# Third attention of a four-layer stack: a bias row through a 128-row product, weight splits moved on GpSimd, and the last products and their normalisation four blocks at a time

**Profiler page.** One profiled execution on the slowest core, in us unless ns is written; L12 is line 12 of the kernel. 1 busy time (PEld: TensorE's weight loads), 2 busy tenths in 40 slices (PEclk: granted clock), 3 DMA queues, 4 the chain that ended last, 5 costly groups with the idle time before them and its releaser, 6 DMA issues.

```text
span 710.1 us, 12871 instructions
## 1 busy us (share of the span) xinstructions
PE 604.5 (85%) x4255; PEld 502.9 (71%) x4255; DVE 398.9 (56%) x1301; ACT 327.7 (46%) x1042; POOL 171.6 (24%) x211
## 2 busy tenths in 40 slices
PE   4689999889789999987999887999998688875386
PEld 4457776769677877765998676899988455544386
DVE  4797888636656776685335646211134566686132
ACT  1267667720035554433433112533443699960264
POOL 6644353200120000112220303121200322234134
PEclk9899999989979999977999557999999799985599
DMA  7300000031099400000117000010100000000462
GB/s 221 80 1 2 2 1 1 1 119 37 9 219 210 73 1 1 1 1 0 32 45 216 15 1 0 31 31 30 59 16 0 1 1 1 1 1 30 124 191 82
DMA packets 33404, 33.55 MB, mean 47 GB/s; under 512 B 8128, under 2 KB 26940, under 8 KB 33349
## 3 DMA queue, kind: packets, MB, share of 16 engines
q1 hardware_dynamic: 31013, 29.17, 16.6%
q10 hardware_dynamic: 1472, 2.10, 1.0%
q0 software_dynamic: 864, 1.59, 0.6%
HBM read 22.54 MB, written 10.76 MB: 47 GB/s over the span
## 4 chain that ended last, share of the span: by engine, by line
PE 60%; DVE 19%; ACT 9%; POOL 4%; issue 4%; DMA 3%; SPq 1%; POOLq 0%; ACTq 0%; DVEq 0%
PE bank L1233 15%; PE bank L730 6%; ACT pr L964 4%; PE bank L767 4%; PE bank L705 4%; PE bank L1213 3%; PE bank L1214 3%; PE bank L1215 3%; PE bank L775 3%; PE bank L782 3%; DVE rope L842 3%; DVE xn L537 2%; DVE rope L845 2%; PE bank L713 2%; DVE stats L515 2%
## 5 line engine op out<-in xcount | busy, mean ns | idle before, releaser
L1391 DVE SCALAR_TENSOR_TENSOR x<-bank,r_cb,x 128x128 f32<-128x128 f32 x192 | 54.2, 344 | 115.2 <-PE bank L1233 114.8
L530 POOL TENSOR_TENSOR rstd<-ve,exponent 128x1 f32<-128x1 f32 (+1 forms) x56 | 34.6, 618 | 295.1 <-DVE ve L520 295.1
L964 ACT ACTIVATE pr<-sc,mx 128x77 f32<-128x77 f32 x256 | 88.4, 348 | 24.7 <-DVE mx L886 24.7
L974 ACT ACTIVATE pT<-bank 77x512 f32<-77x512 f32 x96 | 56.3, 587 | 36.2 <-PE bank L775 35.9
L775 PE MATMUL bank<-ident,pr 128*77 128x128 f32 x384 | 62.0, 287 | 5.7 <-DVE pr L866 5.5
L1300 ACT ACTIVATE hT<-bank,spare 128x512 f32<-128x512 f32 x64 | 43.1, 689 | 49.8 <-PE bank L1215 49.6
L775 PEld LDWEIGHTS bank<-ident,pr 128*77 128x77 f32 x384 | 48.3, 156 | 21.2 <-issue 17.4
L1233 PEld LDWEIGHTS bank<-we,hT 128*128 128x128 f32 x512 | 60.1, 193 | 1.9 <-DMA we<-in_L_experts 0.6
L1233 PE MATMUL bank<-we,hT 128*128 128x128 f32 x512 | 60.4, 276 | 0.4 <-DMA we<-in_L_experts 0.4
L1233 PEld LDWEIGHTS bank<-spare,hT 128*128 128x128 f32 x512 | 59.5, 192 | 1.2
L1233 PE MATMUL bank<-spare,hT 128*128 128x128 f32 x512 | 59.5, 275 | 0.0
(11 more groups left out here) (261 smaller groups left out, 1235.3 us busy)
## 6 DMA issues: line engine op xcount, KB each, us to landing
sent<-far SPq DMA_DIRECT2D x1, 8514.0 KB, 45.4
spare<-in_L_experts SPq DMA_DIRECT2D x16, 256.0 KB, 2.7
hT<-in_L_experts SPq DMA_DIRECT2D x15, 256.0 KB, 3.4
we<-in_L_experts SPq DMA_DIRECT2D x24, 128.0 KB, 2.1
wide_weights<-in_L_experts SPq DMA_DIRECT2D x1, 2048.0 KB, 10.6
pairs<-sent SPq DMA_DIRECT2D x8, 129.0 KB, 3.3
wide_weights<-in_L_xattn_w_kv ACTq DMA_DIRECT2D x2, 512.0 KB, 6.1
qT<-sent SPq DMA_DIRECT2D x6, 129.0 KB, 2.6
```

The lines of the kernel that those rows point to most:

```text
L964: last = nc.scalar.activation(pr[:, g, i, :], sc[:, g, i, :], ACT.Exp, bias=mx[:, g, i:i + 1], accum_out=total[:, g, i:i + 1])
L974: nc.scalar.activation(pT[g][:, :, :], bank[0:K, :].rearrange("p (h t) -> p h t", h=G), ACT.Copy)\
L1391: last = v.scalar_tensor_tensor(x[:, tile, :], bank[:, t * D:(t + 1) * D], s3["cb"][:, tile, bass.ds(2 * i + j, 1)], x[:, tile, :], ALU.mu ...
```

**Timings so far.**

| | before |
|---|---|
| time, median of 3 runs | 707.72 us (703.06 to 712.85) |
| profiled execution: time, span | 711.86 us, 710.1 us |
| TensorE matmuls (PE) busy | 604.5 us (85%) |
| VectorE (DVE) busy | 398.9 us (56%) |
| ScalarE (ACT) busy | 327.7 us (46%) |
| GpSimd (POOL) busy | 171.6 us (24%) |
| mean granted TensorE clock | 0.897 |
| chain that ended last | PE 60%, DVE 19%, ACT 9%, POOL 4%, issue 4%, DMA 3% |

**Reference program.**

```python
def _L2_xattn_ref(encoder_hc, decoder_hq, w_sim, b_sim, W_qv, b_qv):
    ...
    Sim = (encoder_hc @ w1)[:, :, None] + (decoder_hq @ w2)[:, None, :] + jnp.einsum('bid,bjd->bij', encoder_hc * w3, decoder_hq) + b_sim[0]
    A = jax.nn.softmax(Sim, axis=2)
    hq_hat = jnp.einsum('bij,bjd->bid', A, decoder_hq)
    Batt = jax.nn.softmax(jnp.max(Sim, axis=2), axis=1)
    hc_bar = jnp.einsum('bi,bid->bd', Batt, encoder_hc)[:, None, :]
    hc_hat = jnp.broadcast_to(hc_bar, encoder_hc.shape)
    feats = jnp.concatenate([encoder_hc, hq_hat, encoder_hc * hq_hat, encoder_hc * hc_hat], axis=-1)
    hcq = feats @ W_qv + b_qv
    return hcq
...
x = x + jnp.tanh(g_xattn[2]) * _L2_xattn_ref(_layernorm(x, axis=-1), ctx_1024, ...)
x = x + jnp.tanh(g_ffn[2]) * _L2_ffn_ref(_layernorm(x, axis=-1), ...)
```

**Modification.** Four things change. The tile of the bias row gets 128 rows, of which all but the first are zero, and the product that adds it takes all 128 rows of `ones`; the tile is cleared on GpSimd at the start, and the loads of that group wait for it. The split of the next layer's first expert weights comes ahead of the third attention's two normalisation roots on GpSimd, the split of the second expert's weights behind the tokens' splits (before, both came between the roots and the later work). The products with the last three quarters of `W_qv` fill a whole bank with four blocks before VectorE takes them in one instruction, where each block had a bank's turn of its own. The normalisation behind them goes four blocks at a time.

```diff
         wsim = sb("wsim", [D, 3])
         bsim = sb("bsim", [128, 1])
         wqv = sb("wqv", [D, 4, D])
-        bqv = sb("bqv", [1, D])
+        bqv = sb("bqv", [128, D])
...
                 plan_use("hc", 6)
                 for c_ in range(2):
                     plan_use(("own", c_), 2 + c_)
-                for b in range(B):
-                    plan_use(("feat", b), 6 + b % 2)
+                for c_ in range(2):
+                    plan_use(("feat", c_), 6 + c_)
             else:
                 attn[n] = Attention(PROJECTIONS[n], 8 if n == 3 else 64, 8.0 ** -0.5 if n == 3 else 64.0 ** -0.5,
...
         want("w2", wsim[:, :], A["L2_xattn_w_sim"])
         want("w2", bsim[:, :], all_rows(A["L2_xattn_b_sim"], 1))
         want("w2", wqv[:, :, :], A["L2_xattn_W_qv"].rearrange("(n p) d -> p n d", p=128))
-        want("w2", bqv[:, :], row_of(A["L2_xattn_b_qv"]))
+        want("w2", bqv[0:1, :], row_of(A["L2_xattn_b_qv"]))
         want("f2", wr[2][:, :], A["L2_ffn_gate_w"])
         want("f2", br[2][:, :], all_rows(A["L2_ffn_gate_b"], E))
...
         @block.sync
         def _(sp):
             for group, dst, src in plan:
-                if group == "w3":
-                    sp.wait_ge(sem("cleared"), 3)
+                if group in ("w2", "w3"):
+                    sp.wait_ge(sem("cleared"), 4)
                 sp.dma_start(dst, src).then_inc(sem("ld_" + group), 16)
...
         def between_order(n):
             last = len(between_stages(n))
-            if n == 2:
-                places = [(b, 0) for b in range(B)]
-            elif n == 1:
+            if n == 1:
                 places = [(6, 0), (6, 1), (6, 2), (6, 3), (7, 0), (7, 2), (8, 1), (8, 3)]
             else:
                 places = [(6, 3), (7, 0), (7, 1), (7, 2), (7, 3), (8, 0), (8, 1), (8, 3)]
             order = [(places[k], stage, k - stage) for k in range(B - 1) for stage in range(last + 1) if k >= stage]
-            flush = places[B - 1] if n == 2 else (8, 2)
-            order += [(flush, stage, k - stage) for k in range(B - 1, B - 1 + last) for stage in range(last + 1)
+            order += [((8, 2), stage, k - stage) for k in range(B - 1, B - 1 + last) for stage in range(last + 1)
                       if k - stage < B - 1]
             return order + [(places[B - 1], stage, B - 1) for stage in range(last + 1)]
...
         def between_pool(g, n):
             norms = between_stages(n)
+            if n == 2:
+                for c_ in range(2):
+                    norm_root(g, "f2", 4 * c_, 4 * c_ + 4)
+                for c_ in range(2):
+                    split_tokens(g, n, c_)
+                return
             for _, stage, t in between_order(n):
-                if n in (1, 2) and (stage, t) == (0, B - 1):
+                if n == 1 and (stage, t) == (0, B - 1):
                     split_tokens(g, n, 0)
                 if stage < len(norms):
                     norm_root(g, norms[stage], t, t + 1)
-            if n in (1, 2):
+            if n == 1:
                 split_tokens(g, n, 1)
...
             width = 128 * HIDDEN_BLOCKS[n]
             g.wait_ge(sem(f"ld_w1_{n}{j}"), 16 * i + 16)
+            if n == 2 and isinstance(i, int):
+                read(g, hidden_use(1, E // 2 - 1, 2 + j, HIDDEN_BLOCKS[1] - 1))
             if not isinstance(i, int):
                 read(g, hidden_use(n, i - 1, 2 * j + 1, HIDDEN_BLOCKS[n] - 1))
...
                 bank = fill(pe, uses["own", c_])
                 for i in range(4):
                     block = bank[:, i * D:(i + 1) * D]
-                    nc.tensor.matmul(block, ones[0:1, :], bqv[:, :], start=True, stop=False)
+                    nc.tensor.matmul(block, ones[:, :], bqv[:, :], start=True, stop=False)
                     last = nc.tensor.matmul(block, xnT[:, 4 * c_ + i, :], wqv[:, 0, :], start=False, stop=True)
                 last.then_inc(filled[2 + c_], 1)
...
             for b in range(B):
                 last = nc.tensor.matmul(bank[:, b:b + 1], xn[:, b, :], bT[:, b:b + 1], start=True, stop=True)
             last.then_inc(filled[6], 1)
-            for b in range(B):
-                bank = fill(pe, uses["feat", b])
-                pe.wait_ge(sem("by_token"), b // 4 + 1)
-                pe.wait_ge(sem("by_bar"), b + 1)
-                for i, feature in enumerate((attended_context, times_token, times_bar)):
-                    last = nc.tensor.matmul(bank[:, 0:D], feature[:, b, :], wqv[:, i + 1, :], start=i == 0, stop=i == 2)
-                last.then_inc(filled[6 + b % 2], 1)
+            for c_ in range(2):
+                bank = fill(pe, uses["feat", c_])
+                pe.wait_ge(sem("by_token"), c_ + 1)
+                for b in range(4 * c_, 4 * c_ + 4):
+                    pe.wait_ge(sem("by_bar"), b + 1)
+                    block = bank[:, (b - 4 * c_) * D:(b - 4 * c_ + 1) * D]
+                    for i, feature in enumerate((attended_context, times_token, times_bar)):
+                        last = nc.tensor.matmul(block, feature[:, b, :], wqv[:, i + 1, :], start=i == 0, stop=i == 2)
+                last.then_inc(filled[6 + c_], 1)
         def coat_scalar(a):
...
             after(v, uses["hc"])
             for b in range(B):
                 v.tensor_scalar(times_bar[:, b, :], xnT[:, b, :], hc[:, b:b + 1], None, ALU.mult).then_inc(sem("by_bar"), 1)
-            for b in range(B):
-                bank = read(v, uses["feat", b])
-                v.scalar_tensor_tensor(x[:, b, :], bank[:, 0:D], tg[:, 2:3], x[:, b, :], ALU.mult, ALU.add)\
-                 .then_inc(taken[6 + b % 2], 1)
-                after(v, uses["feat", b])
-                between_vector(v, c, 2, (b, 0))
+            for c_ in range(2):
+                bank, half = read(v, uses["feat", c_]), x[:, 4 * c_:4 * c_ + 4, :]
+                v.scalar_tensor_tensor(half, bank[:, :].rearrange("p (b d) -> p b d", b=4), tg[:, 2:3], half, ALU.mult, ALU.add)\
+                 .then_inc(taken[6 + c_], 1)
+                if c_:
+                    norm_end(v, "f2", 0, 4, x, xn)
+                after(v, uses["feat", c_])
+                norm_begin(v, c, "f2", 4 * c_, 4 * c_ + 4, x)
+            norm_end(v, "f2", 4, 8, x, xn)
...
             for j in range(2):
                 g.memset(va8[j][:, :, :], 0.0).then_inc(sem("cleared"), 1)
             g.memset(w["L3o"][:, :], 0.0).then_inc(sem("cleared"), 1)
+            g.memset(bqv[:, :], 0.0).then_inc(sem("cleared"), 1)
             for e in range(E):
                 g.memset(small["pri"][:, :, e:e + 1], float(E - e)).then_inc(done, 1)
...
             g.affine_select(out=headmask[:, :], in_=headmask[:, :], compare_op=ALU.is_ge, fill=0.0, base=7,
                             pattern=[[8, H]], channel_multiplier=-1).then_inc(done, 1)
             g.wait_ge(done, 10 + E)
-            g.wait_ge(sem("cleared"), 3)
+            g.wait_ge(sem("cleared"), 4)
             for n in range(4):
+                if n == 2:
+                    split_expert(g, n, 0, 0)
+                    g.wait_ge(sem("w1_split2"), 1)
                 for c_ in range(2 if n else 0):
                     norm_root(g, f"a{n}", 4 * c_, 4 * c_ + 4)
...
                     sparse_constants(g)
                 if n != 2:
                     mha_pool(g, n)
-                elif n == 2:
+                if n == 1:
                     g.wait_ge(*rooted[-1])
-                if n in (1, 2):
-                    if n == 1:
-                        g.wait_ge(*rooted[-1])
                     for j in range(2):
                         split_expert(g, n, 0, j)
                         g.wait_ge(sem(f"w1_split{n}"), j + 1)
                 between_pool(g, n)
+                if n == 2:
+                    split_expert(g, n, 0, 1)
+                    g.wait_ge(sem("w1_split2"), 2)
                 if n == 3:
                     sparse_pool(g)
```

**Estimate beforehand.** The third attention was taken as bound by a single path through TensorE and VectorE, TensorE mostly at half clock. The terms -1.3 - 3.5 + 0.3 gave -4.5 us, so 703 us, range 696 to 709.

**Effect.** The kernel now needs 1.5% less time.

The changed kernel takes 698.78 us (median of 4 runs, 697.05 to 700.95) against 706.98 us for the kernel before (median of 4, 703.06 to 712.85): 8.2 us less by the medians. The ratio is 0.9854, with a 95% interval of 0.9806 to 0.9901. The profiled execution took 699.11 us, with a span of 697.4 us and a mean granted clock of 0.916, where it was 0.897.

The account below looks back on a forecast made before the run.

Parts of the forecast that it names:

- The bias product: Third attention's projecting products: the 128-row bias was to cost nothing by itself, 0 us; it might only move TensorE's clock.
- The clock: Third attention and later stages: full rows bring TensorE back from 0.50, a little over half likely; 3.5 us less expected.
- The stall: Second half's xn, 4.97 us beside GpSimd's splits against 1.11: moving them saves VectorE 3.86 us, 1.3 on the path.
- The last products by fours: Last products and normalisation: fewer, larger VectorE steps but a later first update; 0.4 us less to 1 more, counted +0.3.
- The way to the other side: Clock at 0.50 throughout, feed-forward net later, xn held up beside the token split: 710 us; slower by over 2%: 0.02.

**Why the prediction was right.**

The forecast was 703 us with a range of 696 to 709; 698.78 us were measured. The direction held, and so did the main idea, that full rows give TensorE its clock back; the size was little more than half of what came. The time lies 2.8 us above the lower end of a range that had been widened for the spread of the runs, so that it fell inside owes something to that width.

**The main cause.** One-row bias products that alternate with products of 128 rows open gaps between the products and leave TensorE at 1.2 GHz for most of the attention; with 128 rows there are no gaps, the clock holds 2.4 GHz through the first projecting products, and after a later fall it comes back. Two runs show it from both sides. The whole change with only that operand put back to one row has a stretch (from the attention's first xn to the expert net's first product) of 52.12 us, as the kernel before (52.13), against 43.40 for the change, and its time is 0.9991 of before (0.9945 to 1.0036) against 0.9854 (0.9806 to 0.9901). The kernel before with only that operand changed has a stretch of 47.20, and its time is 0.9930 of before (0.9891 to 0.9969). A bias product of 32 rows does no better than one row (52.12 us). That the clock does not come back is the plainer half of it: in the kernel before it stayed at half from about 393 to 427 us, nearly always with TensorE shown as busy up to 410.5, while with only the bias operand changed it fell behind an idle stretch at about 400.4 and was back at about 407.2, within the full products.

Whether the clock falls by the few rows, by the gaps or by both is not shown. With the one-row products standing four together, ahead of the 128-row ones, the stretch was 43.42 us, and with alternating products of 64 rows, which have the gaps, 43.33. That would mean that it takes both. But these are one trace each, and in both the clock had been at half some 8 us ahead of the attention, which it had not in any trace that fell.

**The bias product, predicted to cost nothing by itself.** This step failed. At each change between one row and 128 the weights are not loaded under the product before, and at half clock a product takes 0.73 us instead of 0.43. The eight products of one half then take 5.8 us with the gaps at half clock, 3.4 without gaps at half clock, 3.3 with gaps at full clock (0.42 us each, with 64 rows) and 1.8 with neither (0.22 us each). So where the clock stays low, the gaps alone cost TensorE 2.4 us in each half; with only the bias operand changed the second half's eight took 3.07 us instead of 5.65, though five of them still ran at half clock. The prediction's rows show busy time, and TensorE counted as busy through the gaps.

**The clock, predicted at 3.5 us.** The argument was that TensorE, nearly always busy at half clock from 400 to 410.5 us, did not speed up while half its products had one row. That full rows bring the clock back held. But the 3.5 us were a saving of 6 to 7 us weighed by a chance of a little over a half, and most of that saving came: 4.9 us behind the second half's transposes with the bias alone, 6.0 us with the whole change, in both with some 2 us that belong to the gaps (an estimate: 5.65 us for the second half's eight products, less eight times 0.43). The 128-row bias as a whole, forecast at nothing for itself and 3.5 us for the clock, saved 5.0 us up to the copy of hc when it came alone and 8.9 us on top of the moved splits. These are the terms that were mis-sized.

**The stall, predicted at 1.3 us on the path.** Taking the splits away from beside the xn saves VectorE 3.86 us, and TensorE's own half-clock products were to hide all but 1.3. With the splits moved alone it is 1.1 us: right, for a clock that stays low. But the two parts were added as if each kept its price beside the other. With the clock at full and no gaps, TensorE is through with its first projecting products 6.1 us behind the first xn instead of 9.8, and then would have stood idle for the whole stall, as it did with the bias alone (busy 0.95 of 5.0 us, and the clock fell behind it). In the whole change the second half's transposed tokens so come 4.0 us sooner, where the splits alone bring 1.1 and the bias alone 0.1. Together bias and splits save 10.0 us, alone 5.0 and 1.1: 3.9 us belong to neither.

**The last products by fours, predicted at +0.3 us, at most +1.** From the copy of hc to the first expert product they cost 1.2 us in the traces (18.97 against 17.76 us with bias and splits but without the fours). The reason was named in the prediction: the token split lands beside the second half's xn, which takes 2.16 us instead of 1.12. Whether the kernel's time would be better without the fours the runs cannot tell (700.4 against 698.8 us; the ratios, 0.9894 and 0.9854, have intervals that overlap). With the fours alone the cost was 0.56 us.

**The way to the other side** had the clock at 0.50 throughout and the xn stall back beside the token split. The second half of it came about; the first did not.

As a sum: the stretch lost 8.7 us and the time 8.2 us, where -4.5 had been forecast.

On the stall the Trainium skill, "SBUF — State Buffer", section "Who interferes with whom", says that a VectorE instruction in a two-port mode and a GpSimd instruction lock each other out for a whole instruction. The traces agree with the blocking: four xn instructions took 4.97 us beside four GpSimd splits, and 1.11 without them. No run shows which mode the xn instructions ran in.

**What to carry to other kernels.**

Where TensorE is busy without a gap and the granted clock still stands at half, look at the starts of its products and at their weight loads, not at the busy share: products of few rows among full ones open gaps that count as busy, and padding the rows closes the gaps and may buy back the clock for all that follows. Grouping such products may do as well; one trace speaks for it. Two changes that each act on the other's bottleneck have to be priced together, not added. A GpSimd instruction that is off the path belongs beside matmuls, not beside the VectorE instruction that the path waits for.

**What the runs showed of the hardware.**

The clock can fall, and stay low, while the profile shows TensorE busy throughout. In all five traces with alternating bias products of 1 or 32 rows it went from 1.00 to 0.50 within 0.6 us of the first, and behind the fall TensorE was busy in 5.20 of 5.20 us; it stayed at 0.50 for 34 us. In the six with 128, 72 or 64 rows, or with one-row products grouped, it stayed at 1.00 through the first projecting products, with the same wait of 0.78 us and 1.8 to 1.9 us of similarity products ahead of them as in the five. The Trainium skill, "TensorE: Matmul & The Clock Gate", section "What's actually happening", says that the gate follows how busy TensorE has been recently. The traces agree only if "busy" is not the profile's busy time. What it is instead the runs do not settle: the fall came when no more than a product or so of the alternation had run, and of the traces without a fall only those with 128-row bias alone and with 72 rows had the clock at 1.00 all the way before, as the five had.

The gap between products goes by a step between 64 and 72 rows. The Trainium skill, "TensorEngine Tiling (Array Packing)", section "Key Properties", says that a change of tiling mode drains TensorE, and the page's list of modes ("Available Configurations") has 32, 64 and 128 rows. The traces fit it, if a product of at most 64 rows counts as such a mode: 0.42 us from product to product at full clock with 64 rows, 0.22 to 0.26 with 72, and no such gap between products of one kind, of one row or of 128.

A plain two-operand instruction of VectorE was held up as well. The timeline after, where the second weight split now lies beside the routing:

```profile
429.92 1.28 POOL L621 TENSOR_TENSOR w_low<-spare,w_high 128x512 fp32r<-128x512 f32 x1
429.98 1.30 DVE L1356 TENSOR_TENSOR r_ex<-r_L,c_m 128x64 f32<-128x64 f32 x1
```

It took 0.23 us in the kernel before, and 1.30 here, about as long as GpSimd's instruction. The chain that ended last runs through TensorE's expert products at this place, not through VectorE, so no loss is seen on it.
